# Mamba's scan: the sum over states of the second half of the channels on Pool, and a PSUM bank of decays for each half

### What is the reference?

```python
def step(h, inp):
    d, b, c, ut = inp
    dA = jnp.exp(d[:, :, None] * A)
    h = dA * h + (d * ut)[:, :, None] * b[:, None, :]
    y = jnp.einsum('bdn,bn->bd', h, c)      # the sum over states
    return (h, y)
...
y = ys.transpose(1, 0, 2) + u * D
y = y * jax.nn.silu(z)
...
x_f = _mamba(xn, *margs)
x_r = jnp.flip(_mamba(jnp.flip(xn, 1), *margs), 1)
```

### What does the change do?

The first half keeps its identity matmul into bank 2. For the second half, VectorE clears a 128x512 f32 buffer in SBUF at the start of each direction's scan and Pool adds each state's product to it; the last step reads that buffer in place of bank 3. Bank 3 becomes the second half's bank of decays, so a half's decay waits only for the same half's scan of the state before. The semaphore of Pool's clearing of the edges moves to another one.

```diff
-    def dA(self, s):
-        return self.m.bank[s][0][:, :]
+    def dA(self, s, half):
+        return self.m.bank[s][3 * half][:, :]
+
+    def y1(self, s):
+        return cut(self.m.big[s], 5424, N)
@@ mamba_pe
         for n in range(NS):
-            for half in range(2):
-                yield M.scan_at(way, n, 0.6 + 0.5 * half)
-                if half == 1 and n + 1 < NS:
-                    spread(n + 1)
-                pe.wait_ge(*g.at("sc_d", (way, n, "out", half)))
-                if n == 0:
-                    g.wait_free(pe, free, s, 2 + half)
-                last = pe.matmul(m.bank[s][2 + half][:, :], m.const["ident"], M.h(s, 2 * (n % 2) + half),
-                                 start=n == 0, stop=n == NS - 1)
-                last.then_inc(*g.one("sc_y", (way, n, half)))
-                free[s, 2 + half] = ("mb_d", ("yd", way, half))
+            yield M.scan_at(way, n, 0.6)
+            pe.wait_ge(*g.at("sc_d", (way, n, "out", 0)))
+            if n == 0:
+                g.wait_free(pe, free, s, 2)
+            pe.matmul(m.bank[s][2][:, :], m.const["ident"], M.h(s, 2 * (n % 2)), start=n == 0, stop=n == NS - 1)\
+              .then_inc(*g.one("sc_y", (way, n)))
+            if n + 1 < NS:
+                yield M.scan_at(way, n, 1.1)
+                spread(n + 1)
+        free[s, 2] = ("mb_d", ("yd", way, 0))
+        free[s, 3] = ("sc_d", (way, NS - 1, "scan", 1))
@@ mamba_act
-                yield M.at(way, 0.13) if n + half == 0 else M.scan_at(way, n - 1 + half, 0.9 - 0.5 * half)
+                yield M.at(way, 0.13) if n == 0 else M.scan_at(way, n - 1, 0.4 + 0.5 * half)
...
-                if half == 1:
-                    act.wait_ge(*g.at("sc_d", (way, n, "scan", 0)))
-                elif n >= 1:
-                    act.wait_ge(*g.at("sc_d", (way, n - 1, "scan", 1)))
-                act.activation(M.dA(s), M.dl(s, half), ACT.Exp,
+                else:
+                    act.wait_ge(*g.at("sc_d", (way, n - 1, "scan", half)))
+                act.activation(M.dA(s, half), M.dl(s, half), ACT.Exp,
@@ mamba_pool
-                if n >= 2:
-                    pool.wait_ge(*g.at("sc_y", (way, n - 2, half)))
+                if n >= 2 and half == 0:
+                    pool.wait_ge(*g.at("sc_y", (way, n - 2)))
+                elif n >= 2:
+                    pool.wait_ge(*g.at("sc_y1", (way, n - 2)))
                 pool.tensor_tensor(M.h(s, 2 * (n % 2) + half), M.b_rows(s, n // 2)[:, n % 2, :], M.du(s, half), ALU.mult)\
                     .then_inc(*g.one("sc_in", (way, n, half)))
+            if n >= 1:
+                yield M.scan_at(way, n - 1, 1.2)
+                mamba_sum(pool, g, M, way, n - 1)
+        yield M.scan_at(way, NS - 1, 1.2)
+        mamba_sum(pool, g, M, way, NS - 1)
+
+def mamba_sum(pool, g, M, way, n):
+    s = g.s
+    pool.wait_ge(*g.at("sc_d", (way, n, "out", 1)))
+    pool.wait_ge(*g.at("mb_d", ("clear", way)) if n == 0 else g.at("sc_y1", (way, n - 1)))
+    pool.tensor_tensor(M.y1(s), M.y1(s), M.h(s, 2 * (n % 2) + 1), ALU.add).then_inc(*g.one("sc_y1", (way, n)))
@@ mamba_dve
+                if n == 0 and half == 0:
+                    dve.wait_ge(*g.at("mb_d", ("parts", way)))
+                    dve.memset(M.y1(s), 0.0).then_inc(*g.one("mb_d", ("clear", way)))
...
-                dve.tensor_tensor_scan(h, M.dA(s), h, 0.0, ALU.mult, ALU.add)\
+                dve.tensor_tensor_scan(h, M.dA(s, half), h, 0.0, ALU.mult, ALU.add)\
...
-            dve.wait_ge(*g.at("sc_y", (way, NS - 1, half)))
+            dve.wait_ge(*g.at("sc_y" if half == 0 else "sc_y1", (way, NS - 1)))
...
-                                     in1=m.bank[s][2 + half][:, :].rearrange("p (b t) -> p b t", t=T),
+                                     in1=(m.bank[s][2][:, :] if half == 0 else M.y1(s)).rearrange("p (b t) -> p b t", t=T),
```

More of the change, by code:

```diff
@@ L207 @@
     proj="PE: a projection is in PSUM", proj_a="ACT has taken a projection", proj_d="DVE has taken a projection",
-    proj_p="Pool has finished a projection",
+    proj_p="Pool has finished a projection or cleared Mamba's edges",
     scores="PE: scores", shift="DVE: a step of the softmax's shift", prob="ACT: exponentials",
@@ L216 @@
     dn_d="DVE: expert's output added",
-    mb_pe="PE: Mamba", mb_a="ACT: Mamba", mb_d="DVE: Mamba", mb_p="Pool: Mamba",
+    mb_pe="PE: Mamba", mb_a="ACT: Mamba", mb_d="DVE: Mamba",
     sc_bc="PE: a row of C on all partitions", sc_da="ACT: decay", sc_d="DVE: scan", sc_y="PE: state added to y",
-    sc_in="Pool: a state's input",
+    sc_in="Pool: a state's input", sc_y1="Pool: state added to the second half's y",
     qf_pe="PE: quantised network", qf_a="ACT: quantised network", qf_d="DVE: quantised network",
@@ L1852, in mamba_pe @@
         for n in range(NS):
-            for half in range(2):
-                yield M.scan_at(way, n, 0.6 + 0.5 * half)
-                if half == 1 and n + 1 < NS:
-                    spread(n + 1)
-                pe.wait_ge(*g.at("sc_d", (way, n, "out", half)))
-                if n == 0:
-                    g.wait_free(pe, free, s, 2 + half)
-                last = pe.matmul(m.bank[s][2 + half][:, :], m.const["ident"], M.h(s, 2 * (n % 2) + half),
-                                 start=n == 0, stop=n == NS - 1)
-                last.then_inc(*g.one("sc_y", (way, n, half)))
-                free[s, 2 + half] = ("mb_d", ("yd", way, half))
+            yield M.scan_at(way, n, 0.6)
[9 more added lines that the diff above has]
+        free[s, 3] = ("sc_d", (way, NS - 1, "scan", 1))
         yield M.at(way, 0.98)
-        free[s, 0] = ("sc_d", (way, NS - 1, "scan", 1))
+        free[s, 0] = ("sc_d", (way, NS - 1, "scan", 0))
         g.wait_free(pe, free, s, 0)
@@ L1959, in mamba_pool @@
             last = pool.memset(M.xi(s, half)[:, :, at:at + 3], 0.0)
-    last.then_inc(*g.one("mb_p", "pad"))
+    last.then_inc(*g.one("proj_p", ("L2a", "pad")))
     for way in range(2):
@@ L2001, in mamba_dve @@
            .then_inc(*g.one("mb_d", ("xi", half)))
-    dve.wait_ge(*g.at("mb_p", "pad"))
+    dve.wait_ge(*g.at("proj_p", ("L2a", "pad")))
     dve.tensor_tensor(m.x[s][:, :, :], m.x[s][:, :, :], m.xn[s][:, :, :], ALU.add)\
```

### What does the profiler show before the change?

How to read it: one execution, slowest core, us unless ns; L and a number is a source line. 1 busy time by engine, 2 the same in 40 slices (tenths; PEclk the granted TensorE clock), 3 DMA queues, 4 the chain that set the end, 5 groups by cost and what they waited for, 6 DMA issues and landing times.

```text
span 5067.1 us, 78547 instructions
## 1 busy us (share of the span) xinstructions
PE 3738.8 (74%) x26058; PEld 2373.0 (47%) x26058; DVE 3032.4 (60%) x7031; ACT 2023.0 (40%) x3182; POOL 923.4 (18%) x1314
## 2 busy tenths in 40 slices
PE   3858878766877797766786787876588688786655
PEld 1645545323664464533465545543356455453333
DVE  2434883776554586478455378467655558737834
ACT  1223445343333443534333344544334344453422
POOL 0000330331000123133001023133100012303300
PEclk6979999878888998987798899988799799897767
DMA  6020021222121003030321102122211200213121
GB/s 213 1 94 12 26 76 43 86 76 100 53 84 59 21 27 104 10 127 31 110 79 47 55 34 72 47 82 76 102 53 59 82 15 28 73 45 120 34 96 44
DMA packets 181704, 328.76 MB, mean 65 GB/s; under 512 B 13265, under 2 KB 122161, under 8 KB 180913
## 3 DMA queue, kind: packets, MB, share of 16 engines
q1 hardware_dynamic: 181296, 323.59, 18.7%
HBM read 231.87 MB, written 91.67 MB: 64 GB/s over the span
## 4 chain that ended last, share of the span: by engine, by line
issue 38%; PE 32%; DVE 12%; POOL 7%; DMA 5%; ACT 5%; SPq 2%; DVEq 0%; POOLq 0%; ACTq 0%
PE bank L1645 4%; POOL sb_big L1973 4%; PE bank L1656 3%; PE bank L1860 3%; PE bank L988 2%; PE bank L967 2%; POOL sb_rs L1413 2%; DVE sb_big L2075 2%; PE bank L492 2%; PE bank L547 2%; DMA sb_big<-key_parts 1%; DMA sb_big<-query_parts 1%; PE bank L915 1%; PE bank L970 1%; PE bank L946 1%
## 5 line engine op out<-in xcount | busy, mean ns | idle before, releaser
L1973 POOL TENSOR_TENSOR sb_big<-sb_big 128x512 f32<-128x512 f32 x384 | 496.6, 1299 | 862.3 <-PE bank L1860 534.2
L1860 PE MATMUL bank<-sb_big,sb_weights_const 128*128 128x512 f32 x768 | 482.0, 714 | 87.4 <-DVE sb_big L2080 85.6
L1936 ACT ACTIVATE bank<-sb_big,sb_Aneg 128x512 f32<-128x512 f32 x512 | 351.9, 687 | 422.5 <-DVE sb_big L2075 312.6
L2075 DVE TENSOR_TENSOR_SCAN sb_big<-bank,sb_big 128x512 f32<-128x512 f32 x384 | 467.4, 1217 | 82.8 <-ACT bank L1936 73.5
L1116 ACT ACTIVATE sb_big<-bank 77x512 f32<-77x512 f32 (+1 forms) x512 | 302.5, 592 | 454.0 <-PE bank L988 411.4
L967 PE MATMUL bank<-sb_big 128*77 128x128 bf16 (+1 forms) x2560 | 356.6, 230 | 164.5 <-issue 72.1
L1231 DVE TENSOR_REDUCE sb_small<-bank 128x4 f32<-128x308 f32 (+1 forms) x512 | 265.8, 525 | 318.9 <-PE bank L946 311.8
L1413 POOL TENSOR_TENSOR sb_rs<-sb_ve,sb_weights_const 128x4 f32<-128x4 f32 x112 | 113.6, 1015 | 1821.9 <-DVE sb_ve L1399 1821.9
L967 PEld LDWEIGHTS bank<-sb_big 128*77 128x77 bf16 (+1 forms) x2560 | 267.7, 115 | 261.8 <-issue 202.9
L970 PE MATMUL bank<-sb_topT,sb_pick 128*77 128x128 bf16 (+1 forms) x2048 | 298.9, 226 | 0.0
L1656 PE MATMUL bank<-sb_weights_L1f,sb_big 128*128 128x128 f32 x2048 | 280.6, 281 | 12.3 <-DVE sb_x L1725 11.7
(11 more groups left out here) (334 smaller groups left out, 7717.3 us busy)
## 6 DMA issues: line engine op xcount, KB each, us to landing
sb_big<-query_parts SPq DMA_DIRECT2D x160, 512.0 KB, 6.6
sb_big<-state_rows SPq DMA_DIRECT2D x128, 512.0 KB, 3.8
query_parts<-sb_big SPq DMA_DIRECT2D x120, 384.0 KB, 3.3
sb_big<-key_parts SPq DMA_DIRECT2D x64, 512.0 KB, 9.0
sb_big<-context_key_parts SPq DMA_DIRECT2D x64, 308.0 KB, 3.5
key_parts<-sb_big SPq DMA_DIRECT2D x48, 384.0 KB, 4.4
context_key_parts<-sb_big SPq DMA_DIRECT2D x48, 231.0 KB, 3.9
sb_big<-masked_key_parts SPq DMA_DIRECT2D x32, 308.0 KB, 3.8
```

What stands on the lines that cost most here:

```text
L1860: last = pe.matmul(m.bank[s][2 + half][:, :], m.const["ident"], M.h(s, 2 * (n % 2) + half), start=n == 0, stop=n == NS - 1)
L1936: act.activation(M.dA(s), M.dl(s, half), ACT.Exp, scale=m.Aneg[:, NS * half + n:NS * half + n + 1])\
L1973: pool.tensor_tensor(M.h(s, 2 * (n % 2) + half), M.b_rows(s, n // 2)[:, n % 2, :], M.du(s, half), ALU.mult)\
L2075: dve.tensor_tensor_scan(h, M.dA(s), h, 0.0, ALU.mult, ALU.add)\
```

### What were the times without the change?

| | before |
|---|---|
| median of 3 runs | 5074.99 us (5069.9 to 5075.92) |
| profiled execution, its span | 5068.93 us, 5067.1 us |
| TensorE (PE) busy | 3738.8 us, 74% |
| weight loads (PEld) busy | 2373.0 us, 47% |
| VectorE (DVE) busy | 3032.4 us, 60% |
| ScalarE (ACT) busy | 2023.0 us, 40% |
| Pool busy | 923.4 us, 18% |
| mean granted TensorE clock | 0.862 |

### What was expected?

It took TensorE to bound the four scans beside the experts (80 us gained) and VectorE's work to stay in the other twelve (36 us of waiting gone); less a third for the clock, 80 us, giving 4995 us, range 4900 to 5085.

### Did it help?

Faster: a run takes 1.7% less time than it did.

The changed kernel takes 4984.2 us (median; 4981.29 to 4988.8), the kernel before, with the run beside it, 5072.49 us: a ratio of 0.9826, 95% interval 0.9809 to 0.9843, or 88 us less.

The account below looks back on a forecast made before the run.

Parts of the forecast that it names:

- VectorE would lose its waits for decays: In twelve scans not beside the experts, a second bank lets ScalarE work ahead; about 3 us each goes, 36 us.
- TensorE's relief would bring 80 us in the four scans beside the experts: TensorE is the limit there; 16 x 2 x 0.63 = 20 us of identity matmuls goes, four times.
- one dense stretch of 60 us: While the scan runs beside the experts, TensorE is busy 56.87 of 60 us at full clock.
- a less busy TensorE would be granted a lower clock: At 1130 to 1230 us TensorE, busy 52%, is granted 0.73; a less busy one may get less; a third off.
- deduction of 36 us: The third taken off the summed gains of 80 and 36 us for a lower TensorE clock, leaving 80 us.
- Pool would not be a limit: In a scan step Pool needs 3 x 1.3 = 3.9 us, no longer than VectorE; additions have nearly a step of slack.
- The rival: Pool's additions hold up next inputs and normalisation, 0.5 us on 256 steps, matmul gain lost: about 5130 us; slower 0.18.

### Why was the prediction right, and where its sum was not?

The prediction said 4995 us, 80 us less. It added 80 us from shorter TensorE work in the four scans that run beside the experts and 36 us from waits for decays in the other twelve, and took a third off for a lower TensorE clock. The kernel took 4984.2 us against 5072.49 us, a ratio of 0.9826 (0.9809 to 0.9843), 88 us less. The causes named were the right ones, but that the total came so near is in part luck: the gain from TensorE's load did not arise where the prediction put it, the decays were worth more once that load was gone, and some 20 us were lost outside the scans, for which it had no term.

The main cause is that VectorE no longer waits for the decays of a single bank, 105.5 us of idle time in the kernel before and none after, and that with half the identity matmuls gone less of this time goes over into waits for TensorE: those are 149.5 us during the scans after the change, and 177.7 us with the second bank alone. Each part alone, as a ratio to the kernel before; the load counts as there, too, where matmuls of the removed ones' size that wait for nothing were put back:

| | matmul load there | matmul load gone |
|---|---|---|
| one bank of decays | 1 (before); 1.0018 with the sum on Pool | 0.9961 |
| a PSUM bank for each half | 0.9926; 0.9915 with the sum on Pool | 0.9826 (the change) |

Decays alone bring 0.7% and the relief of TensorE alone 0.4%; the two sum to 57 us, and the change brings 88 us. With the sum on Pool in all four kernels it is 52 and 29 us, 81 us, against 97 us, and those 16 us are no more than the intervals leave open. So at most a third of the gain is had only when both are done.

Why one part alone gives less can be read from what VectorE waits for. In the kernel before, its scans waited for decays (ACT) for this long, in us and times:

```profile
  ACT bank L1936: 105.5, 104
```

The next three fences show its waits in one scan, the second stream's backward one of the first pass: in the kernel before (1056.9 to 1165.2 us), with a second PSUM bank of decays alone (1056.3 to 1158.6 us), and after the change (1048.0 to 1142.8 us). Each line ends with us in total, times, longest; L2075 and L2074 are the scans, L2079 their product with C, L1252 and L1231 the other stream's attention.

```profile
DVE sb_xn L2075 <- ACT bank L1936: 5.8, 3, 3.7
DVE sb_big L2075 <- ACT bank L1936: 5.0, 7, 1.0
DVE sb_small L1252 <- PE bank L998: 3.5, 3, 1.4
...
DVE sb_small L1231 <- PE bank L946: 1.7, 3, 1.2
...
```

```profile
DVE sb_small L1252 <- PE bank L998: 6.2, 4, 2.5
DVE sb_big L2079 <- PE bank L1846: 2.7, 2, 2.0
DVE sb_small L1231 <- PE bank L946: 2.5, 4, 1.2
...
DVE sb_big L2074 <- ACT bank L1935: 0.2, 1, 0.2
```

```profile
DVE sb_small L1252 <- PE bank L998: 3.3, 3, 1.6
DVE sb_small L1231 <- PE bank L946: 1.9, 3, 1.2
...
```

Added up over the sixteen scans of each trace, VectorE's idle time in us by what ended it, beside the length of the scans:

| kernel | decays | TensorE | the rest | scans |
|---|---|---|---|---|
| before | 105.5 | 116.0 | 42.8 | 1651.6 |
| second PSUM bank, matmuls kept | 0.2 | 177.7 | 57.2 | 1601.8 |
| Pool sum, one bank | 80.0 | 123.3 | 44.2 | 1610.9 |
| Pool sum, one bank, load put back | 108.5 | 125.0 | 44.9 | 1643.8 |
| after, load put back | 3.4 | 181.4 | 62.6 | 1593.0 |
| after | 0.0 | 149.5 | 60.4 | 1551.2 |

When the wait for decays goes and the load stays, 62 us of it come back as waits for TensorE; only without the load do these fall, to 149.5 us. VectorE's idle time in the scans falls by 54 us with both parts; its busy time in them falls by 42 us as well (1360.7 to 1318.9 us), which was not broken down. Inside the scans the two parts nearly add up: 50 us for the second bank alone, 41 us for the Pool sum alone, 100 us for both. But every altered kernel lost 15 to 27 us outside its scans, either part alone as much as both (20 to 24 us), so adding up the two single gains counts that loss twice. That is most of the difference between 57 and 88 us.

**That VectorE would lose its waits for decays: right, and under-sized.** The prediction gave this term 36 us, all of it in the twelve scans that don't run beside the experts. With the matmul load there, the second bank brought 0.7% of 5076 us, 38 us, and these twelve scans became 39 us shorter, the other four 11 us; with the load gone it brought 68 us (0.9961 - 0.9826, of 5072 us). The prediction added its two terms up and so had no place for the difference.

**That TensorE's relief would bring 80 us in the four scans beside the experts, 20 us in each, and nothing in the others: the step that failed.** It read TensorE as the limit from one dense stretch of 60 us, busy 56.87 us. Over that whole scan of 117 us TensorE was busy 99.90 us and VectorE 96.48 us, and VectorE's work stays (93.95 us of 111 us after). Those four scans became shorter by 5.8 us each in the mean, by both parts together; the other twelve, for which 3 us were forecast, by 6.4 us, and the second stream's backward scan by 12.3 us. With loads of the removed matmuls' size put back into the changed kernel, with no waits of their own, 45 us came back, over all four kinds of scan (4.3, 2.7, 0.5 and 3.1 us in each). So about 45 us of the gain are the matmuls' load, of some 260 us of TensorE time that those loads took (630.0 us for all identity matmuls in that run, 368.3 us in the changed kernel): less than a fifth of the time taken off TensorE reached the end. TensorE is not the sole limit in the scans: in the kernel before it ended 116.0 of VectorE's 264 us of idle time there.

**That a less busy TensorE would be granted a lower clock: right.** The mean granted clock fell from 0.862 to 0.837, and went back to 0.862 with the load put back; with the load gone but one bank of decays it was 0.831. In the backward scan of the first stream it fell from 0.93 to 0.81 while TensorE's busy share fell from 74% to 69%. These are the identity matmuls of the kernel before, by form:

```profile
L1860 PE MATMUL bank<-sb_big,sb_weights_const 128*128 128x512 f32 x768 | 482.0, 714 | 87.4 <-DVE sb_big L2080 85.6
...
L1860 PE MATMUL bank<-sb_xn,sb_weights_const 128*128 128x512 f32 x256 | 156.9, 698 | 5.7 <-DVE sb_xn L2080 5.3
```

They are busy 638.9 us; after, the half that stays is busy 368.3 us. TensorE's other work was busy 3738.8 - 638.9 = 3099.9 us before, 3579.8 - 368.3 = 3211.5 us after and 3750.5 - 630.0 = 3120.5 us with the load put back. So of 271 us taken off TensorE 112 us came back as longer times of its other work. The prediction's deduction of 36 us was a guess at what of this would reach the end; the 45 us above have it in them already. Taken off the 80 us for TensorE alone it would leave 44 us, near the 45 us measured, but by luck, since most of these did not arise in the scans named; what the clock alone cost the end wasn't measured. The Trainium skill, page "TensorE: Matmul & The Clock Gate", Part 1, says that "the default state is throttled, and activity releases the throttle"; the fall to 0.837, and the 0.862 with the load put back, agree.

**That Pool would not be a limit: right.** Three operations of 1.3 us a state, 3.9 us, fit into the time of a state, which was 5.7 to 7.1 us in the changed kernel's scans. With the additions left out the ratio was 0.9837 (0.9819 to 0.9856), no faster. The rival, that Pool's fixed order would hold up inputs and the other stream's normalisation, is refuted for this kernel: the scans waited 5.0 us for Pool in all, and VectorE's waits for Pool during the sixteen scans, the normalisation's among them, were 10.8 us before and 10.9 us after. The time that the prediction gave this rival, 5130 us, does not follow from its terms: 0.5 us on 256 steps is 128 us, which with the 36 us for decays gives 5167 us; 5130 us come out only with the 73.5 us of one group's waits in place of the 36 us. With Pool's sum but with one bank and the load put back, the ratio was 1.0018 (1.0006 to 1.0029), so the moves to Pool by themselves gain nothing and cost some 9 us.

What stays open is what takes the 20 us outside the scans (they are there with the clock at 0.862 too), and which single steps hand VectorE's wait on from a decay to TensorE: the sums above show the exchange, and no run took a step apart.

### What carries over to other kernels?

The densest part of a stretch does not tell what busy time taken off an engine is worth; what the other engines wait for over the whole stretch does. Here under a fifth of the matmul time reached the end, and 112 of 271 us went into longer times of TensorE's other work, at a lower granted clock. A buffer that lets a producer work ahead removes one wait, and the next limit takes part of it back: of 105.5 us of waits for decays, 62 us returned as waits for TensorE until its load was cut too. So do the two parts both singly and together before dropping either: alone they brought 0.7% and 0.4%, together 1.7%. An idle engine is a good place for a sum if its additions have a whole step of slack; the gain is then in what the move frees, since the move itself brought nothing here.

### What did the runs show of the hardware?

With the second half's decays in SBUF and not in PSUM, a VectorE scan of 128x512 f32 took a mean of 1439 ns (1378 ns in the other buffer group) and up to 2339 ns, against 1213 ns (mean) and 1224 ns (most) for one that read its decays from PSUM in the same kernel; Pool's products of the same size took up to 2280 ns. The median stayed at 1215 ns, so some scans were held up and most were not. These two forms are from that kernel's view of groups by form (busy time and mean ns):

```profile
L2073 DVE TENSOR_TENSOR_SCAN sb_big<-bank,sb_big 128x512 f32<-128x512 f32 x256 | 310.4, 1213 | 7.2 <-POOL sb_big L1971 7.2
...
L2073 DVE TENSOR_TENSOR_SCAN sb_big<-sb_big 128x512 f32<-128x512 f32 x128 | 184.2, 1439 | 0.0
```

That kernel gained 12 us, while with these decays in a PSUM bank, and both halves' products summed in one bank to free it, the gain was 36 us, both by the medians. The Trainium skill, page "SBUF — State Buffer", section "SBUF: two separate sides", says that a VectorE operation with two SBUF inputs and a Pool operation that reads SBUF lock each other out for a whole instruction; the longest scan, 2339 ns, lies just below a scan of 1213 ns and a Pool product of about 1285 ns (the median) one after the other, 2498 ns, which agrees.
